# A wider software pipeline for the second attention of a two-layer hybrid block

**Profiler page.** The page is one execution under the profiler, slowest core; times in us unless marked ns, Lnnn a source line. Parts: engine busy times, 40 slices in busy tenths (PEclk is TensorE's granted clock), DMA queues, the critical chain, the costliest instruction groups (busy, mean ns, idle before and its releaser), DMA issues. The chain is left out here.

```text
span 1300.4 us, 22324 instructions
## 1 busy us (share of the span) xinstructions
PE 994.4 (76%) x5824; PEld 709.0 (55%) x5825; DVE 719.5 (55%) x2391; ACT 510.2 (39%) x1151; POOL 437.5 (34%) x598
## 2 busy tenths in 40 slices
PE   5889889888716999999256877658853199999980
PEld 3554555545315888888123444334432188888870
DVE  4666776666453666666354464345322366666655
ACT  2355554545413555555113322222221055555540
POOL 0133544555471333333132233343243223333330
PEclk8598898888857999999676777666665599999995
DMA  5332323232211111111223321321100111111106
GB/s 155 77 75 73 84 64 89 75 84 65 68 50 29 43 43 41 41 44 37 61 72 85 89 55 41 81 65 23 45 23 27 41 36 42 42 42 43 41 24 194
DMA packets 82151, 78.35 MB, mean 60 GB/s; under 512 B 15021, under 2 KB 59702, under 8 KB 82084
## 3 DMA queue, kind: packets, MB, share of 16 engines
q1 hardware_dynamic: 69156, 58.58, 17.9%
q0 software_dynamic: 8704, 16.87, 4.1%
q10 hardware_dynamic: 4224, 2.10, 0.6%
HBM read 28.87 MB, written 21.18 MB: 38 GB/s over the span
## 5 line engine op out<-in xcount | busy, mean ns | idle before, releaser
L1166 POOL DMA_INDIRECT by_token<-sb_y_out,sb_to_row x144 | 141.4, 982 | 336.5 <-DVE sb_y_out L1158 306.8
L1115 PE MATMUL ps_ey<-sb_w_all,sb_h_hi 128*128 x576 | 144.6, 284 | 3.2 <-DVE sb_y_out L1158 3.2
L1116 PE MATMUL ps_ey<-sb_w_all,sb_h_lo 128*128 x576 | 144.1, 280 | 0.0
L1143 DVE TENSOR_TENSOR sb_h_lo<-ps_eh,sb_h_hi 128x512 fp32r<-128x512 f32 x144 | 99.6, 692 | 48.6 <-ACT sb_h_hi L1126 48.6
L1149 DVE SCALAR_TENSOR_TENSOR sb_h<-ps_eg,sb_up 128x512 f32<-128x512 f32 x144 | 99.6, 692 | 28.6 <-PE ps_eg L1107 22.2
L1115 PEld LDWEIGHTS ps_ey<-sb_w_all,sb_h_hi 128*128 128x128 f32 x576 | 108.3, 188 | 10.4 <-issue 4.1
L1116 PEld LDWEIGHTS ps_ey<-sb_w_all,sb_h_lo 128*128 128x128 f32 x576 | 108.7, 189 | 6.5
L1133 ACT COPY sb_y_low<-ps_ey 128x128 f32<-128x128 f32 x144 | 38.3, 266 | 163.4 <-PE ps_ey L1116 163.4
L1129 ACT COPY sb_up<-ps_eu 128x512 f32<-128x512 f32 x144 | 84.6, 588 | 19.3 <-PE ps_eu L1104 2.8
L1126 ACT CAST sb_h_hi<-ps_eh 128x512 fp32r<-128x512 f32 x144 | 84.6, 587 | 17.3 <-PE ps_eh L1095 10.6
L1095 PE MATMUL ps_eh<-sb_ident,sb_h 128*128 128x128 f32 x576 | 87.9, 275 | 2.7 <-DVE sb_h L1149 2.7
(11 more groups left out here) (342 smaller groups left out, 2312.1 us busy)
## 6 DMA issues: line engine op xcount, KB each, us to landing
sb_xg<-gathered SPq DMA_DIRECT2D x144, 64.5 KB, 1.8
sb_q_stack_a<-sb_q_hi_a SPq DMA_DIRECT2D x128, 64.0 KB, 2.0
sb_w_raw_a<-in_w_ffn SPq DMA_DIRECT2D x19, 256.0 KB, 4.6
sb_q_stack_a<-sb_q_lo_a SPq DMA_DIRECT2D x64, 64.0 KB, 2.0
sb_halves_b<-by_token SPq DMA_DIRECT2D x16, 256.0 KB, 3.1
sb_k_stack_b<-sb_k_hi_b SPq DMA_DIRECT2D x32, 128.0 KB, 2.5
sb_q_stack_b<-sb_q_hi_b SPq DMA_DIRECT2D x32, 128.0 KB, 2.9
sb_parts_out<-by_token SPq DMA_DIRECT2D x16, 256.0 KB, 5.0
```

The source lines that it names most:

```text
L1115: pe.matmul(ps_y[:, 0:2 * D], h_hi[:, k, cols], W_all[:, w_d], start=(c == 0), stop=False)
L1116: mm = pe.matmul(ps_y[:, 0:2 * D], h_lo[:, k, cols], W_all[:, w_d], start=False, stop=(c == FC - 1))
L1143: dve.tensor_tensor(h_lo[:, k, :], ps_h[:], h_hi[:, k, :].bitcast(F32), ALU.subtract).then_inc(hl_done, 1)
L1166: pool.indirect_dma_start(by_token, bass.IndirectOffsetOnAxis(ap=to_row[:, k:k + 1], axis=0), y[:, k, :], None, bounds_check=2 * TOKENS - ...
```

**Starting point.**

| what | value |
|---|---|
| measured time, median of 3 | 1302.47 us (1299.68 to 1306.98) |
| time of the profiled execution | 1302.58 us |
| its span | 1300.4 us |
| TensorE matmul busy | 994.4 us, 76% |
| TensorE weight load busy | 709.0 us, 55% |
| VectorE busy | 719.5 us, 55% |
| ScalarE busy | 510.2 us, 39% |
| GpSimd busy | 437.5 us, 34% |

**Task.**

```python
def reference(x, wq, wk_down, wv_down, wk_up, wv_up, wo, b_wq, b_wk, b_wv, b_wo, Wr, Wg, Wu, Wd):
    x = x + attn_a(layernorm(x), wq, wk_down, wv_down, wk_up, wv_up, wo)
    x = x + ffn(layernorm(x), Wr, Wg, Wu, Wd)
    x = x + attn_b(layernorm(x), b_wq, b_wk, b_wv, b_wo)
    x = x + ffn(layernorm(x), Wr, Wg, Wu, Wd)
    return x

def attn_b(x, wq, wk, wv, wo):        # H = 2 heads of 64, T = 512
    q, k, v = (split_heads(x @ w.T) for w in (wq, wk, wv))
    q, k = rope(q * 64 ** -0.25), rope(k * 64 ** -0.25)
    energy = einsum('bhtd,bhld->bhtl', q, k) + causal_mask
    return merge(einsum('bhtl,bhld->bhtd', softmax(energy), v)) @ wo.T

def ffn(x, Wr, Wg, Wu, Wd):           # 8 experts, 2 chosen for each token, DFF = 512
    scores = softmax(x @ Wr.T)
    k_scores, k_ids = top_k(scores, 2)
    combine = one_hot_sum(k_ids, k_scores / (k_scores.sum(-1) + eps))
    h = relu(einsum('td,efd->etf', x, Wg)) * einsum('td,efd->etf', x, Wu)
    return einsum('te,etd->td', combine, einsum('etf,edf->etd', h, Wd))
```

**Modification.** The schedule of attention B is rewritten, and some buffers of both attentions change. Abbreviated:

- In B a consumer runs one step (`LATE`) behind its producer: the Exp, the row maxima and the copies out of PSUM, and the mask two steps behind. `LEAD` (steps from the scores to the transposed scores) goes from 16 to 26, and the scores of one batch are spread at 4 steps instead of 2. The pipeline of B has 296 steps instead of 274.
- The small matmul rounds of B use three PSUM banks; the transposed scores give up one of theirs.
- B gets a third stage in the ring of stacked q and k, double `halves`, its own `xrT`, and, like A already, two router row buffers `rows`, with two buffers for `at_row`. The rotary addition, the split and the rest are steps of their own.
- `values` waits for the masks of the groups that it reads, piece by piece, instead of for all groups of the batch; it starts 7 steps earlier in B.
- The space for these buffers is that of the last two experts. Their weights are split in A's steady part (24 pieces, one in 6 steps instead of 18, one in 8), written to DRAM (`w_spill`, 12 writes of 256 KB), and read back in one transfer at the end of A, and once more during B.

```diff
+        w_spill = nc.dram_tensor("w_spill", (P, (E - EARLY) * EXPERT), F32, kind="Internal").ap()
...
-            S_STEP = 1 if A else 2
-            LEAD = 16
+            S_STEP = 1 if A else 4
+            LEAD = 16 if A else 26
...
-            RING_S = 3 if A else 2
+            RING_S = 3
             RING_V = 3
-            RING_P, OWN_P = (20, 8) if A else (7, 7)
-            RING_R = 2 if A else 1
-            PIECES = 3 * EARLY
...
-            VALUES = 11 if A else 20
-            STACK = -20 if A else -23
-            MAX_T, NEG = (-5, -4) if A else (-6, -5)
+            RING_P, OWN_P = (16, 4) if A else (6, 6)
+            BANKS_S, BANKS_ST, BANKS_M = (2, 2, 2) if A else (2, 1, 3)
+            LATE = 0 if A else 1
+            LN_LAG = 4 if A else 5
+            PIECES = 3 * E
+            PIECE_STEP = 6
+            VALUES = (8, 10, 9, 11, 12, 13) if A else (13, 14, 17, 21, 18, 22)
+            Z_TAKEN, Z_FIXED, Y_TAKEN = (11, 13, 14) if A else (22, 24, 25)
+            STACK = -20 if A else -35
+            MAX_T, NEG = (-5, -4) if A else (-7, -5)
...
-            FIRST, LAST = -48 if A else -72, 20 * (BATCH - 1) + 62
...
+            FIRST, LAST = -52 if A else -92, 20 * (BATCH - 1) + 64
...
+                     dict(fin=27, add=28, r_norm0=35, r_norm1=36, rt=38, rows=40, logit=41, score=43, choose0=43, choose1=44, choose2=45,
+                          choose3=46, pair=46, choose4=47, weigh0=48, count=49, weigh1=50, place0=51, place1=52, weigh2=52))
...
+            def send_at(tau):
+
+                return [(n, i) for n in range(BATCH) for i in range(2 * TPB) if tau == 20 * n + i + (
+                    (60 if n == BATCH - 3 else 51) if A else (53 if n == BATCH - 1 else 63))]
...
+                def spill(sp, piece):
+
+                    e, k = divmod(piece - 3 * EARLY, 3)
+                    for to, half in zip(in_expert(w_spill, e, k), (w_hi, w_lo)):
+                        sp.dma_start(to, raw_shape(piece, half[:]).bitcast(F32)).then_inc(spilled, 16)
...
+                        ready = {0: H, 1: 2 * H, 2: GROUPS}[kts[0]] if A else {0: 3, 1: 4, 2: GROUPS}[kts[0]]
+                        pe.wait_ge(masked, GROUPS * q + ready)
                         out = ps_z if sums else ps_y
                         if piece == 0:
-                            pe.wait_ge(masked, GROUPS * (q + 1))
...
-                        group = group_at(tau, 0, ST_STEP)
+                        group = group_at(tau - LATE, 0, ST_STEP)
...
-                                    act.wait_ge(ln_ready, r + 5)
-                                    wait(act, rows_in, 16 * 2 * TPB * (r - RING_R + 1))
...
+                                    act.wait_ge(ln_ready, r + LN_LAG + 1)
+                                    wait(act, rows_in[r % 2], 16 * 2 * TPB * (r // 2))
...
+                        if tau == (LAST - 1 if A else 20 * (BATCH - 2)):
+                            if A:
+                                sp.wait_ge(y_full, NQ)
+                                sp.wait_ge(spilled, 32 * (PIECES - 3 * EARLY))
+                            else:
+                                sp.wait_ge(st_full, GROUPS * (BATCH - 2))
+                                sp.wait_ge(part_step, 2 * BATCH)
+                            sp.dma_start(W_all[:, EARLY * EXPERT:].bitcast(F32), w_spill).then_inc(w_back, 16)
```

More of the change, by code:

```diff
@@ new lines, in attention @@
+            AFTER = (dict(fin=27, add=28, r_norm0=33, r_norm1=34, rt=37, rows=37, logit=39, score=41, choose0=41, choose1=42, choose2=43,
+                          choose3=44, pair=44, choose4=45, weigh0=46, count=47, weigh1=48, place0=48, place1=49, weigh2=49) if A else
+                     dict(fin=27, add=28, r_norm0=35, r_norm1=36, rt=38, rows=40, logit=41, score=43, choose0=43, choose1=44, choose2=45,
+                          choose3=46, pair=46, choose4=47, weigh0=48, count=49, weigh1=50, place0=51, place1=52, weigh2=52))
@@ L260, in attention @@
                     k_hi, k_lo = T("k_hi", [P, SEQ], F32R), T("k_lo", [P, SEQ], F32R)
-                    q_stack = [T(f"q_stack{a}", [P, RING_S, H, SEQ], F32R) for a in range(2)]
-                    k_stack = [T(f"k_stack{a}", [P, RING_S, H, SEQ], F32R) for a in range(2)]
+                    over = nc.alloc_sbuf_tensor_at("sb_over_b", [P, 4 * H * SEQ], F32R, offset=w_at + 4 * EARLY * EXPERT)
+                    halves = nc.alloc_sbuf_tensor_at("sb_halves_b", [P, 2, 2, TPB, D], F32,
+                                                     offset=w_at + 4 * EARLY * EXPERT + 16 * H * SEQ)
+                    q_ring, k_ring = ([T(f"{w}_stack{a}", [P, RING_S - 1, H, SEQ], F32R) for a in range(2)] for w in "qk")
+                    q_stack, k_stack = ([[ring[a][:, k, :, :] for k in range(RING_S - 1)] +
+                                         [over[:, (i + a) * H * SEQ:(i + a + 1) * H * SEQ].rearrange("p (h n) -> p h n", n=SEQ)]
+                                         for a in range(2)] for i, ring in ((0, q_ring), (2, k_ring)))
                     cos, sin = T("cos", [P, SEQ]), T("sin", [P, SEQ])
                     rot = [T(f"rot{a}", [P, SEQ]) for a in range(3)]
-                    xn, xrT = rot[0][:].rearrange("p (t d) -> p t d", d=D), rot[1][:]
-                    halves = T("halves", [P, 2, TPB, D])
+                    xn, xrT = rot[0][:].rearrange("p (t d) -> p t d", d=D), T("xrT", [P, SEQ])[:]
                 mx = T("mx", [P, 2, TPB, H])
-                neg_max = T("neg_max", [H, SEQ], F32R)[:] if A else q_stack[1][96:96 + H, 0, 0, :]
+                neg_max = T("neg_max", [H, SEQ], F32R)[:] if A else q_stack[1][0][96:96 + H, 0, :]
                 z_inv = T("z_inv", [P, SEQ])
@@ L273, in attention @@
                 ln_y, ln_u, ln_rstd, ln_nmr = T("ln_y", [P, W]), T("ln_u", [P, W]), T("ln_rstd", [P, W]), T("ln_nmr", [P, W])
-                rows = T("rows", [P, RING_R, 2, TPB, XROW])
+                rows = T("rows", [P, 2, 2, TPB, XROW])
                 gap, score, ranked = T("gap", [P, TPB, E]), T("score", [P, TPB, E]), T("ranked", [P, TPB, E])
@@ L279, in attention @@
                 t_den = T("t_den", [P, TPB])
-                at_sum, at_row = T("at_sum", [P, 2, TPB]), T("at_row", [P, 2, TPB], U32)
-                ps_s = [psum(f"s{i}{kind}", on) for i in range(2)]
-                ps_st = [psum(f"st{i}{kind}", on) for i in range(2)]
+                at_sum, at_row = T("at_sum", [P, 2, TPB]), T("at_row", [P, 2, 2, TPB], U32)
+                ps_s = [psum(f"s{i}{kind}", on) for i in range(BANKS_S)]
+                ps_st = [psum(f"st{i}{kind}", on) for i in range(BANKS_ST)]
                 ps_y, ps_z = psum(f"y{kind}", on), psum(f"z{kind}", on)
-                ps_m = [psum(f"m{i}{kind}", on) for i in range(2)]
+                ps_m = [psum(f"m{i}{kind}", on) for i in range(BANKS_M)]
                 x_first, x_rest, q_in, w_in, consts_in = (N("x_first"), N("x_rest"), N("q_in"), N("w_in"),
@@ L304, in attention @@
                                                                    N("r_paired"))
-                r_counts, r_counted, r_placed, rows_in, rows_tag = (N("r_counts"), N("r_counted"), N("r_placed"), N("rows_in_" + kind),
+                r_counts, r_counted, r_placed, rows_in, rows_tag = (N("r_counts"), N("r_counted"), N("r_placed"), [N(f"rows_in{k}_" + kind) for k in range(2)],
                                                                     N("rows_tag"))
@@ L308, in attention @@
                 if not A:
-                    part_in, part_step, roped, rot_ready, lo_ready = ([N("part_in0"), N("part_in1")], N("part_step"), N("roped"),
+                    part_in, part_step, roped, rot_ready, lo_ready = ([[N(f"part_in{u}{k}") for k in range(2)] for u in range(2)], N("part_step"), N("roped"),
                                                                       N("rot_ready"), N("lo_ready"))
@@ L347, in attention @@
                 if A:
[L348 to L351, removed]
+                    base = RING_S * SEQ
+                    wq_t, wo_r = (prob_over[:, base + k * HA * D:base + (k + 1) * HA * D].rearrange("p (h d) -> p h d", h=HA)
+                                  for k in range(2))
+                    base += 2 * HA * D
+                    wku, wvu = (prob_over[:, base + k * DV:base + (k + 1) * DV] for k in range(2))
+                    before = prob_over[:, base + 2 * DV:base + 2 * DV + P]
                     q_loads = [(wku, io["a_wku_t"]), (wq_t, io["a_wq_t"].rearrange("(h k) d -> k h d", k=P))]
@@ L502, in bank_round @@
                             for t in range(TPB):
-                                mm = pe.transpose(out[:, bass.ts(t, P)], rows[:, n % RING_R, 0, t, 0:D], ident[:])
+                                mm = pe.transpose(out[:, bass.ts(t, P)], rows[:, n % 2, 0, t, 0:D], ident[:])
                         elif w == "logit":
@@ L602, in act_program @@
                             act.activation(ln_y[:, cols], ln_log[:, cols], ACT.Exp, scale=-0.5).then_inc(ln_guess, 1)
```

(87 more changed lines are left out.)

112 lines of the change are left out of this document (53 added, 59 removed).

**Outcome.** Run time went down by 10.8%.

The changed kernel takes 1162.8 us (median of 4, 1158.46 to 1168.15), beside 1303.97 us for the kernel before on the same chip: ratio 0.892, 95% interval 0.887 to 0.897, or 141 us less. The profiled execution is the longest of the four: 1168.15 us (span 1166.3 us), some 5 us more than the median.

A forecast was written before the change was run, and what follows sets the result against it. The prediction took attention B to be bound by waits between engines in a fixed order. B's 65 us (periods) and 27 (end) less, 14 (beginning) more, and A's 4 less make 82: 1302 to about 1220 us, range 1182 to 1260.

The forecast's parts named there:

- B is bound by waits and not by an engine: Attention B, 401 us: TensorE busy only 250 us, about 165 us of full-clock work; engines wait on each other in fixed order.
- The single row buffer is the costliest wait: Attention B: ScalarE stands 74 us until each batch's scatter has landed, 11 us a batch; a second buffer removes this.
- the 33 us of TensorE's waiting that the prediction named: Attention B: TensorE stands with ScalarE for the single row buffer, 33 us or more at one line.
- A period of 27 us, about 65 us less in seven: Attention B's middle: the time per batch falls from 36.5 to 27 us, about 65 us less over seven periods.
- the forecast of 82: Whole kernel: 78 us less in attention B and 4 us less in A, taken from 1302 us.
- its floors: Attention B, work per batch: VectorE 22 us (174 us in eight), TensorE 21 us at full clock.
- The end 27 us shorter: Attention B, last maxima to experts: a serial chain through the row buffer falls from 95 to 68 us with two buffers.
- The beginning 14 us longer: Attention B's beginning: more batches prepared before the first scores, so it grows from 51 to about 65 us.
- Attention A 4 us less: Attention A: the split leaves GpSimd (some 8 us), 12 writes and a 3 MB read-back are added; net 4 us less.
- The read-back of the weights could hold up the stack transfers: Slower case, about 1325 us in all: the read-back delays the stack transfers by 15 us; chance of slower 0.07.
- a single bank of transposed scores keep the period at 35 us: Same slower case, attention B: this bank and the steps behind hold the period at 35 us; chance of slower 0.07.

**Why the prediction named the right side and missed the time.**

The main cause of the 141 us: attention B was bound by waits between engines that each follow a fixed order, and TensorE's granted clock fell with the waits. In seven periods of B (a period is the time from one batch to the next) TensorE idled 63.9 of 255 us at a clock of 0.68; after the change it idles 11.6 of 161 us at 0.90, with the same work (busy time times clock 130 and 134 us). The runs divide the gain in this order:

- a second router row buffer in B, alone, in the old schedule: 1298.5 to 1242.3 us, 56 us; the period falls from 36.5 to 31.6 us and the end of B from 94.8 to 70.7 us;
- the rest of the change but for the router's steps and the scatters: to 1216.7 us, 26 us (between these two traces the seven periods lose 26 us and attention A 15, while B's beginning and end grow by 5 and 8 and the second experts by 4);
- the router's steps in B one to four steps earlier: to 1196.1 us, 21 us;
- the eight scatters of a batch one in a step from step 63, not two in a step from step 54 and ahead of a mask: to 1162.8 us, 33 us.

These shares belong to this order. Spreading the scatters in the old schedule brought 5 us, and taking the second buffer away from the new schedule, with the router's old steps, cost 12 us. A wait is worth what TensorE has ready beside it: with one buffer in the new schedule ScalarE still waited 57.2 us for the scatter (74.3 before), but TensorE waited 3.5 us for ScalarE's rows in the seven periods, and 16.8 before.

Point by point:

- **B is bound by waits and not by an engine: right.** The trace after shows TensorE busy in 149.4 of 161 us in the middle, so now it is the limit there.
- **The single row buffer is the costliest wait: right in kind.** It is the largest piece that was isolated, and it gave 4.9 of the 13.6 us by which the period fell. Of the 33 us of TensorE's waiting that the prediction named, 23.6 lie in the end of B and 9.2 in the seven periods; with 7.6 us at the same line's other PSUM bank the seven periods hold 16.8 us, and the buffer alone took 16.6 us from their idle time.
- **A period of 27 us, about 65 us less in seven: the step that failed, by its size.** The period is 22.9 us, and the seven lost 95.1 us. Of the 52 us by which the two traces' difference (134 us) exceeds the forecast of 82 (by the medians it is 59), this is the largest part, 29 us. The prediction gave its floors and then 27 us with no working between them. It said that the slow clock follows the idle time, but nothing in its sum prices this: of 94 us gained in the middle 42 are the same matmuls at a higher clock. It also took the floor too high. It divided all of B's work by eight, 21 us for TensorE at full clock and 22 us for VectorE; in the seven periods alone it was 130 / 7 = 19 us and 120.15 / 7 = 17 us, since B's beginning and end hold work of their own.
- **The end 27 us shorter: nearly right,** it was 31.0 us; the buffer alone gave 24.
- **The beginning 14 us longer: too much,** it grew by 5.9 us (50.4 to 56.3).
- **Attention A 4 us less: too little,** 13.3 us. Its transfers of the maxima run from 41.2 to 316.2 us and not from 45.2 to 325.9. From 84 to 284 us TensorE's idle time did not fall (21.4 us before, 24.3 after), but the clock is 0.97 and not 0.88. The buffer alone left A as it was (394.3 us for 395.6). Which part of the rest does this was not tried; in A the change also moves the router's steps three or four steps earlier and splits the weights at other steps.
- **The read-back of the weights could hold up the stack transfers, and a single bank of transposed scores keep the period at 35 us: neither did.** The read-back landed in 12.5 us, with no wait of TensorE for it, and the kernel with the second bank given back took 1164.2 us.

The Trainium skill, "TensorE: Matmul & The Clock Gate", section "HAM oscillation — how this bites in real kernels", describes short bursts of matmuls that start at the slow clock again after each wait for a transfer. The traces here agree in kind: in the new schedule with the old scatters and router steps, the granted clock was 0.50 (1.2 GHz) for 16 us behind a wait of 4.5 us for a mask. The mean granted clock of the middle was 0.68, 0.73, 0.78, 0.81, 0.90 as TensorE's idle share fell from 25% to 21, 13, 10 and 7%. "DMA: Bandwidth & Descriptors", section "Anatomy of one DMA — SWDGE (gpsimd) path", of the Trainium skill has about 2.0 us plus the bytes at 436 GB/s for a transfer issued from GpSimd; as an estimate that makes 9.2 us for 3 MB. The read-back here was issued from the sync engine, and its measured 12.5 us is the figure that counts.

What stays open: the 26 us of the second step are not divided further. Of its parts in B, the lag of one step between producer and consumer (1158.3 us without it), the values group by group (1160.3 in a block), the spread of the scores with the longer lead (1161.5 in a block) and the third PSUM bank (1164.2 without it) each changed nothing when taken away alone. The earlier preparation with the rotary steps apart, and the third ring place of the stacks, were not tried alone. With all these parts in, TensorE's waits for the transfer of the row maxima (20.4 us in seven periods of the old schedule with two row buffers) are gone from the trace. That each part fills the steps between the maxima and the first transposed scores would explain why one can go; that is argued, not shown. Nor is it shown why the router's later steps cost 21 us: TensorE's waits for masks in B rise from 24.1 to 32.1 us with them, which is a part of it at most.

**What to carry to other kernels.**

In a pipeline of fixed steps, look for the engine that stands for a buffer, and for a block of long instructions on a lesser engine (here eight scatters of 1.27 us each on GpSimd, ahead of a mask) that TensorE waits for through others. Price the removal of a wait by the idle time and by the busy time at the clock that follows: here 42 of the 94 us gained in seven periods came from the second. Take the floor from the window of the steady part alone, and do not add up the parts of a schedule: four of them could be taken away one at a time at no cost.

**What the runs showed of the hardware that was not expected.**

The sum of TensorE's idle time did not fix its clock. In attention A, from 84 to 284 us, it idled 21.4 us at a granted clock of 0.88 before and 24.3 us at 0.97 after; the clock was at its lower level in 50 of the 200 us before and in 11 after. In the seven periods of B the clock was 0.90 in the changed kernel (11.6 us idle of 161) and 0.95 and 0.94 without the lag and with the old PSUM banks (10.6 of 153 and 10.6 of 156). The lower level took 31, 17 and 20 us of these windows. One place shows it: behind an idle stretch of 1.85 us the changed kernel ran at the lower level for some 10 us, and without the lag the same stretch was 1.52 us and the clock stayed up. First the changed kernel, then the one without the lag (busy time of TensorE, its weight loads, VectorE, ScalarE and GpSimd, then the clock):

```profile
711.00:720.00 9.00, 9.00 (x24) 4.80 (x24) 4.87 (x26) 2.29 (x5) 0.70 (x2) 0.50 0.78 183
706.00:716.00 10.00, 10.00 (x48) 5.41 (x48) 6.56 (x33) 4.57 (x11) 0.96 (x3) 1.00 0.78 182
```

The four executions of the changed kernel alone had mean granted clocks of 0.873 to 0.886 and took 1158.46 to 1168.15 us, the longest at the lowest clock. So one profiled execution is not enough to rank two schedules that are 1% apart.

An indirect scatter (128 rows) kept GpSimd busy for 0.97 us, and the next one began 1.27 us after it; eight of them with one addition between took 11.1 us.
